# A selective scan whose rows of C, and part of whose B, are spread over the partitions by DMA, with part of the dt·u·B products on GpSimd

**Profiler page.** The page is one execution under the profiler, slowest core; times in us unless marked ns, Lnnn a source line. Parts: engine busy times, 40 slices in busy tenths (PEclk is TensorE's granted clock), DMA queues, the critical chain, the costliest instruction groups (busy, mean ns, idle before and its releaser), DMA issues.

```text
span 1948.9 us, 25273 instructions
## 1 busy us (share of the span) xinstructions
PE 1449.9 (74%) x5768; PEld 772.1 (40%) x5768; DVE 1441.9 (74%) x2052; ACT 1040.0 (53%) x2097; POOL 810.5 (42%) x804
## 2 busy tenths in 40 slices
PE   8767667666667678666666666676759969999959
PEld 4433333333333334333333333333433328569732
DVE  1339999999999963499999999999445462831256
ACT  0656666666666645666666666666234433501124
POOL 0006667666667640266676666766400010000000
PEclk9989999999999999899999999999979986997779
DMA  6000000000000000000000000000100000001000
GB/s 253 1 0 1 1 1 1 1 2 1 1 1 1 0 1 0 1 1 1 1 1 1 2 1 1 1 2 1 46 1 1 1 0 1 1 1 40 1 1 24
DMA packets 3755, 19.16 MB, mean 10 GB/s; under 512 B 1369, under 2 KB 2393, under 8 KB 2649
## 3 DMA queue, kind: packets, MB, share of 16 engines
q1 hardware_dynamic: 3611, 17.60, 2.5%
HBM read 16.47 MB, written 1.13 MB: 9 GB/s over the span
## 4 chain that ended last, share of the span: by engine, by line
PE 34%; DVE 32%; issue 16%; ACT 9%; POOL 7%; DVEq 1%; POOLq 0%; DMA 0%; ACTq 0%
DVE big L1127 12%; DVE big L1153 10%; ACT psum L846 6%; POOL nb L289 5%; PE psum L355 5%; PE psum L661 3%; PE psum L405 2%; PE psum L466 2%; PE psum L481 2%; DVE big L1310 2%; PE psum L651 2%; PE psum L442 2%; PE psum L386 2%; PE psum L677 2%; PE psum L707 2%
## 5 line engine op out<-in xcount | busy, mean ns | idle before, releaser
L1153 DVE TENSOR_TENSOR_SCAN big<-psum,big 128x367 f32<-128x367 f32 x768 | 700.6, 944 | 5.0 <-ACT psum L846 3.4
L289 POOL TENSOR_TENSOR big<-big 128x367 f32<-128x367 f32 x384 | 390.7, 1020 | 416.2 <-DVE big L1153 397.3
L846 ACT ACTIVATE psum<-big,mw 128x367 f32<-128x367 f32 x776 | 440.6, 568 | 136.2 <-DVE big L1153 94.1
L289 POOL TENSOR_TENSOR nb<-big 128x367 f32<-128x367 f32 x384 | 363.2, 946 | 170.1 <-DVE big L1153 162.9
L386 PE MATMUL psum<-big,sel 128*128 128x367 bf16 x386 | 128.4, 333 | 338.0 <-DVE big L1127 332.3
L405 PE MATMUL psum<-nb,cst 128*128 128x367 f32 x768 | 279.0, 480 | 24.1 <-POOL nb L289 24.1
L405 PE MATMUL psum<-big,cst 128*128 128x367 f32 x768 | 283.0, 480 | 0.7
L853 ACT ACTIVATE big<-psum 128x367 f32<-128x367 f32 x386 | 183.3, 475 | 179.2 <-PE psum L393 104.1
L386 PEld LDWEIGHTS psum<-big,sel 128*128 128x128 bf16 x386 | 37.2, 96 | 527.7 <-DVE big L1127 517.3
L1127 DVE TENSOR_TENSOR big<-big,psum 128x734 f32<-128x734 f32 x192 | 172.2, 897 | 8.6 <-PE psum L386 6.1
L1127 DVE TENSOR_TENSOR big<-dtu,psum 128x734 f32<-128x734 f32 x192 | 172.2, 897 | 6.2 <-PE psum L386 5.8
(11 more groups left out here) (220 smaller groups left out, 2111.0 us busy)
## 6 DMA issues: line engine op xcount, KB each, us to landing
big<-in_x SPq DMA_DIRECT2D x4, 2176.0 KB, 18.5
mw<-in_mw SPq DMA_DIRECT2D x2, 852.0 KB, 17.9
big<-in_e SPq DMA_DIRECT2D x1, 1682.5 KB, 7.0
big<-in_e SPq DMA_DIRECT2D x1, 1364.0 KB, 6.6
out_h<-H SPq DMA_DIRECT2D x6, 183.5 KB, 1.9
big<-in_inp SPq DMA_DIRECT2D x1, 1024.0 KB, 16.5
big<-in_mphi SPq DMA_DIRECT2D x1, 768.0 KB, 10.6
big<-in_w SPq DMA_DIRECT2D x1, 289.1 KB
```

The lines of the kernel that those rows point to most:

```text
L289: nc.gpsimd.tensor_tensor(prod[j % 4], HB[:, j, :], csb[n % 2], ALU.mult).then_inc(hc_done, 1)
L846: nc.scalar.activation(decay_bank(si, j), dt_[q][:, half * TC:(half + 1) * TC], ACT.Exp, scale=col(l, M_A + half * NS + n)).then_inc(da_re ...
L1153: nc.vector.tensor_tensor_scan(HB[:, j, :], decay_bank(si, j), dbu[n % 2][:, half * TC:(half + 1) * TC], 0.0 if first else HB[:, j, TC - 1 ...
```

**Timings so far.**

- median of 3 runs: 1957.78 us (1955.2 to 1958.08)
- profiled execution: 1951.05 us, span 1948.9 us
- whole span, busy: PE 1449.9, DVE 1441.9, ACT 1040.0, POOL 810.5 us
- 250 to 690 us (440 us, scan of layer 1): PE 301.17, DVE 432.68, ACT 289.53, POOL 303.25 us; granted clock 1.00
- 780 to 1330 us (550 us, scan of layer 2): PE 373.73, DVE 514.87, ACT 357.65, POOL 357.65 us; granted clock 0.98
- 1330 to 1949 us (619 us, all that follows): PE 521.18, DVE 309.43, ACT 221.07, POOL 53.02 us; granted clock 0.86

**Computes.**

```python
def selective_scan(u, dt, A, Bm, Cm, Dp):          # D = 256 channels, N = 16 states
    dA = jnp.exp(dt[..., None] * A)
    dBu = (dt * u)[..., None] * Bm[:, :, None, :]
    def step(h, inp):
        dA_t, dBu_t, C_t = inp
        h = dA_t * h + dBu_t
        return (h, jnp.einsum('bdn,bn->bd', h, C_t))
    ...
    return ys.swapaxes(0, 1) + u * Dp

ssm = jnp.einsum('btd,ed->bte', u, xproj_w)
dt_r, Bm, Cm = (ssm[..., :R], ssm[..., R:R + N], ssm[..., R + N:])
dt = jax.nn.softplus(jnp.einsum('btr,dr->btd', dt_r, dtproj_w) + dtproj_b)
A = -jnp.exp(A_log)
y = selective_scan(u, dt, A, Bm, Cm, Dp)
y = y * jax.nn.silu(gate)
```

**Change tried.** Each slot's B and C rows (f32) are written to a DRAM scratch once, and rows are read back broadcast to 128 partitions by DMAs issued on SyncE: 16 rows of C (into six buffers) and 7 of B (three buffers) per slot. TensorE's C matmuls and ScalarE's copies of C are gone. B for the other 9 states is still spread by TensorE, now as one f32 matmul with a column of the identity, so the bf16 split (two VectorE pieces, three ScalarE ones) is gone as well. GpSimd makes dt·u·B for the states 2, 4, ..., 14, two states ahead of the C product it makes next; VectorE makes the other nine. One of VectorE's softplus pieces becomes a square on ScalarE, so four pieces are left. The sums of y trail by two states and run over into the next slot, where y is evicted at state 2 and gated at state 3. The decays have four PSUM banks where they had three. The hardware loops are unrolled to 12 slots per layer.

```diff
-PD = 7
-
+PD = 4
+
+VEC_DRIVEN = (0, 1, 3, 5, 7, 9, 11, 13, 15)
+POOL_DRIVEN = (2, 4, 6, 8, 10, 12, 14)
...
 SKIP_AT = 12
-POOL_GATE_AT = 3
-PE_PIECE_AT = (0, 2, 4)
-ACT_PIECE_AT = (1, 2, 4, 6, 4, 7, 5, 7, 8, 9, 10, 11, 12, 13)
-DVE_PIECE_AT = (6, 11, 20, 22, 28, 29, 30)
+EVICT_AT, GATE_AT = 2, 3
+PE_PIECE_AT = (0, 3, 4)
+ACT_PIECE_AT = (3, 5, 6, 5, 6, 6, 7, 7, 8, 8, 9, 11, 11)
+DVE_PIECE_AT = (19, 24, 26, 28)
...
-        bcs = [scan_buffer(184).bitcast(bf16)[:, 0:TC] for _ in range(2)]
+        ssm = [scan_buffer(TC) for _ in range(2)]
...
+        dbup = [hn2[:, 1113 * i + 4:1113 * i + 4 + UW] for i in range(2)]
+        spare_rows = [hn2[:, at:at + TC] for at in (738, 1851, 2230, 2597, 2964, 3343, 3710, 4077)]
+        csb += spare_rows[0:4]
+        bsb, ssm = spare_rows[4:7], ssm + spare_rows[7:8]
...
+        bc_rows = nc.dram_tensor("bc_rows", (3, 2 * NS, TC), fp32).ap()
...
+        def scan_sp(sp, l):
+
+            def save(S):
+                sp.wait_ge(pre_act, 3 * S + 1)
+                sp.dma_start(bc_rows[S % 3], ssm[S % 3][0:2 * NS, :]).then_inc(saved[S % 3], 16)
+
+            save(SLOTS * l)
+            for s in range(SLOTS):
+                S = SLOTS * l + s
+                sp.wait_ge(saved[S % 3], 16 * (S // 3 + 1))
+                for n in range(NS):
+                    if n in POOL_DRIVEN:
+                        g = NP * S + POOL_DRIVEN.index(n)
+                        if g >= 3:
+                            sp.wait_ge(pool_dbu, g - 2)
+                        sp.dma_start(bsb[g % 3], bc_rows[S % 3, n:n + 1, :].broadcast_to([128, TC])
+                                     ).then_inc(bload[g % 3], 16)
+                    g = NS * S + n
+                    if g >= 6:
+                        sp.wait_ge(hc_done, 2 * (g - 5))
+                    sp.dma_start(csb[g % 6], bc_rows[S % 3, NS + n:NS + n + 1, :]
+                                 .broadcast_to([128, TC])).then_inc(cload[g % 6], 16)
+                    if n == 8 and s + 1 < SLOTS:
+                        save(S + 1)
 
...
@@ -276,26 +312,40 @@
 
         def scan_pool(pool, l):
 
-            with pool.Fori(0, 2) as bp:
-                for si in range(6):
-                    s = 6 * bp + si
-                    S = 12 * l + s
-                    for j in range(2 * NS):
-                        n = j // 2
-                        if j % 2 == 0:
-                            pool.wait_ge(ccopied, 193 * l + 16 * s + n + 1 + CR_CC)
-                        pool.wait_ge(y_acc, 32 * S + j - 3 + CR_YACC)
-                        pool.wait_ge(scanned, 32 * S + 2 * l + j + 1 + CR_SCAN)
-                        nc.gpsimd.tensor_tensor(prod[j % 4], HB[:, j, :], csb[n % 2],
+            def gate(S):
+                pool.wait_ge(y_out, 2 * S + 2)
+                g = SG[:, (S % SLOTS) * UW:(S % SLOTS + 1) * UW]
+                nc.gpsimd.tensor_tensor(g, g, y1, ALU.mult).then_inc(gated, 1)
+
+            for s in range(SLOTS):
+                S = SLOTS * l + s
+                for n in range(NS):
+                    if n + 2 in POOL_DRIVEN:
+                        k = POOL_DRIVEN.index(n + 2)
+                        g = NP * S + k
+                        if k == 0:
+                            pool.wait_ge(pre_dve, PD * S + 4)
+                        pool.wait_ge(bload[g % 3], 16 * (g // 3 + 1))
+                        if g >= 2:
+                            S2, m = (S, n - 2) if k >= 2 else (S - 1, POOL_DRIVEN[k - 2])
+                            pool.wait_ge(scanned, 32 * S2 + 2 * m + 2)
+                        nc.gpsimd.tensor_tensor(
+                            dbup[g % 2].rearrange("p (h t) -> p h t", h=2),
+                            dtu[S % 2].rearrange("p (h t) -> p h t", h=2),
+                            bsb[g % 3].unsqueeze(1).broadcast_to([128, 2, TC]),
+                            ALU.mult).then_inc(pool_dbu, 1)
+                    g = NS * S + n
+                    pool.wait_ge(cload[g % 6], 16 * (g // 6 + 1))
+                    for half in range(2):
+                        j = 2 * n + half
+                        if 32 * S + j >= 4:
+                            pool.wait_ge(y_acc, 32 * S + j - 3)
+                        pool.wait_ge(scanned, 32 * S + j + 1)
+                        nc.gpsimd.tensor_tensor(prod[j % 4], HB[:, j, :], csb[g % 6],
                                                 ALU.mult).then_inc(hc_done, 1)
-                        if j == POOL_GATE_AT:
-
-                            pool.wait_ge(y_out, 2 * S + CR_YOUT)
-                            g = big1[:, ds((SLOTS + s) * UW, UW)]
-                            nc.gpsimd.tensor_tensor(g, g, y1, ALU.mult).then_inc(gated, 1)
-            pool.wait_ge(y_out, 24 * (l + 1) + CR_YOUT)
-            g = SG[:, 11 * UW:12 * UW]
-            nc.gpsimd.tensor_tensor(g, g, y1, ALU.mult).then_inc(gated, 1)
+                    if n == GATE_AT and s > 0:
+                        gate(S - 1)
+            gate(SLOTS * l + SLOTS - 1)
 
         @block.gpsimd
...
-        def rep_c(pe, l, s, n, q):
-            pe.wait_ge(ccopied, 193 * l + 16 * s + n + CR_CC)
-            q = (q + n // NS) % 2
-            m = NS + n % NS
-            nc.tensor.matmul(bank(4), sel[:, m:m + 1].broadcast_to([128, 128]),
-                             bcs[q], start=True, stop=True).then_inc(crep, 1)
+        def rep_b(pe, l, s, n):
+
+            S = SLOTS * l + s
+            g = NV * S + VEC_DRIVEN.index(n)
+            if g > 0:
+                pe.wait_ge(dbu_done, g)
+            if n == 0:
+                pe.wait_ge(pre_act, 3 * S + 1)
+            nc.tensor.matmul(bank(2), ident[:, n:n + 1].broadcast_to([128, 128]), ssm[S % 3],
+                             start=True, stop=True).then_inc(brep, 1)
...
+                for n in range(NS):
+                    if n == 0:
+                        rep_b(pe, l, s, 1)
+                    if n + 2 in VEC_DRIVEN:
+                        rep_b(pe, l, s, n + 2)
+                    if n == NS - 2 and s + 1 < SLOTS:
+                        rep_b(pe, l, s + 1, 0)
+                    if n in PE_PIECE_AT and s + 1 < SLOTS:
+                        pre_pe(pe, l, s + 1, PE_PIECE_AT.index(n))
+                    if n >= 2:
+                        sum_state(pe, l, s, n - 2)
+                    elif s > 0:
+                        sum_state(pe, l, s - 1, NS - 2 + n)
+            for n in range(NS - 2, NS):
+                sum_state(pe, l, SLOTS - 1, n)
...
+                nc.scalar.activation(ssm[S % 3], bank(7), ACT.Identity).then_inc(pre_act, 1)
+            elif piece < 3:
+                act.wait_ge(pre_mm, 3 * S + piece + 1)
                 nc.scalar.activation(xdt[:, cols], bank(7), ACT.Identity,
...
-            elif piece < 12:
-
-                act.wait_ge(sp_exp, 2 * p + half + 1)
+            elif piece < 9:
+
+                act.wait_ge(sp_exp, 2 * S + half + 1)
...
-        def decay_bank(si, j):
-
-            return bank((3, 5, 6)[(2 * NS * si + j) % 3])
-
+        def decay_bank(j):
+
+            return bank(3 + j % 4)
+
...
-        def copy_c(act, l, s, n):
-
-            act.wait_ge(crep, 193 * l + 16 * s + n + 1)
-            act.wait_ge(hc_done, 32 * (12 * l + s) + 2 * n - 2 + CR_HC)
-            nc.scalar.activation(csb[n % 2], bank(4), ACT.Identity).then_inc(ccopied, 1)
+        def evict_y(act, S):
+
+            for half in range(2):
+                act.wait_ge(y_acc, 32 * S + 31 + half)
+                if S > 0:
+                    act.wait_ge(gated, S)
+                nc.scalar.activation(y1[:, half * TC:(half + 1) * TC], bank(half),
+                                     ACT.Identity).then_inc(y_out, 1)
...
+                pre_act_piece(act, l, 0, piece)
+            for s in range(SLOTS):
+                S = SLOTS * l + s
+                for n in range(NS):
+                    decay(act, l, s, 2 * n)
+                    decay(act, l, s, 2 * n + 1)
+                    if n == EVICT_AT and s > 0:
+                        evict_y(act, S - 1)
+                    for piece, at in enumerate(ACT_PIECE_AT):
+                        if at == n and s + 1 < SLOTS:
+                            pre_act_piece(act, l, s + 1, piece)
+            evict_y(act, SLOTS * l + SLOTS - 1)
...
-        def pre_dve_piece(dve, l, slot, q, piece):
-
-
-            p = 13 * l + slot
-            b = bcs[q]
-            lo, hi = slice(64, 128), slice(96, 128)
+        def pre_dve_piece(dve, l, slot, piece):
+
+
+            S = SLOTS * l + slot
+            q = S % 2
             if piece == 0:
 
-                dve.wait_ge(bc_cast, 3 * p + 1)
-                dve.wait_ge(pre_act, 3 * p + 2)
-                nc.vector.tensor_tensor(res[lo], ssmf[lo], b[lo], ALU.subtract).then_inc(pre_dve, 1)
+                dve.wait_ge(sp_sq, 2 * S + 2)
+                nc.vector.scalar_tensor_tensor(dt_[q], dt_[q], 1.0 / LEAD - 0.0625 / LEAD ** 4, spl,
```

(173 more changed lines are left out.)

53 lines of the change are left out of this document (26 added, 27 removed).

**Effect.** Slower: a run takes 2.5% more time than it did.

The changed kernel takes 2006.31 us (median; 2004.69 to 2007.41) against 1956.49 us before: the ratio is 1.0249, with a 95% interval of 1.023 to 1.0268. It is slower, where 1879 us were forecast. The profiled execution has a span of 2003.6 us (1948.9 before).

The account below looks back on a forecast made before the run. GpSimd was to bound the scan: 27.8 + 11.4 + 1.6 + 2.7 = 43.5 us a slot, plus 0.7 for waits, 44.2. Saving 24 x (47.5 - 44.2) = 79 us gave 1879 us, range 1845 to 1925.

Parts of the forecast that it names:

- VectorE gives seven products and three dt pieces away: In the scan: seven products of 0.896 us and three pieces leave VectorE, about 9 us a slot.
- GpSimd becomes the pace at 43.5 us a slot: In the scan: 32 products 27.8 us, seven of 734 elements 11.4, gate 1.6, stretch about 2.7.
- VectorE at 38.5 us a slot: In the scan: VectorE's 47.5 us a slot less about 9 us of work taken away.
- charged GpSimd 2.7 us a slot: Four all-SBUF VectorE pieces a slot each stretch the GpSimd product beside them from 0.83 to 1.56 us.
- That row: Earlier kernel's profile row: a VectorE piece with all operands in SBUF stretches the GpSimd product beside it to 1.56 us.
- the waits for y at the slot's edge go: At the slot's edge in the scan: waits for y were to disappear; no separate size given.
- allowed 0.7 us for bunched work: At the slot's end: 0.7 us for waits where VectorE's own work is bunched, making 44.2 us a slot.
- GpSimd's operations of 734 elements: In the scan: seven products moved to GpSimd, 1.613 us each in the profile, about 1.63 with the step, 11.4 us.
- The other side named in the forecast: Scan's broadcast rows: 24 serial transfers a slot, each 2.1 us or more, give 50.4 us, about 2028 us; slower 0.13.

**Why the prediction was wrong.**

The forecast was 1879 us: VectorE gives seven products and three dt pieces away, GpSimd becomes the pace at 43.5 us a slot, and a slot takes 44.2 us instead of 47.5. Measured were 2006.31 us and 51.25 us a slot.

**The main cause.** VectorE makes dt for the next slot in four operations between its scans, and each of them reads two operands from SBUF. The change filled GpSimd, and the first of these pieces, issued while GpSimd was behind with its products, had to wait until GpSimd had done what it could do: it took 6.33 us (median of 24) where it takes 0.92 us with GpSimd idle, and in one slot (issued at 417.89 us) GpSimd's operations joined until 423.57 and it ended 0.78 us after them. With all four pieces reading one operand from PSUM instead, in the same places and with the same waits (dt then has wrong values, so that kernel only serves to price the conflict), they took 0.89 to 0.96 us in the median and the kernel 1860.26 us: the conflict is worth 146 us, more than the whole distance to the forecast (127 us). By its busy time, GpSimd's own stretch is 1.5 us a slot of that, 36 us in 24 slots; the rest goes with VectorE's waits and what hangs on them. A pause of GpSimd for the first piece alone (a wait before its C products of state 8, nothing left out) brought 2006.31 us down to 1929.32 us.

The Trainium skill, "SBUF — State Buffer", section "SBUF: two separate sides", says that a VectorE operation with two SBUF inputs and a GpSimd operation that reads SBUF take a shared port pair by an exclusive lock, held for the whole instruction by whichever starts first, while the other is blocked. The trace agrees that either blocks the other: a GpSimd product took 1.56 us in place of 0.83 where VectorE came first, the first piece 6.33 us in place of 0.92 where GpSimd did, and 0.90 us with an operand in PSUM. It does not agree that the wait is over with the instruction that came first: the piece waited for the GpSimd operation under way and for five more behind it.

**The step that failed: who pays.** The forecast knew of the contention. It saw a GpSimd product stretched from 0.83 to 1.56 us beside such a piece, charged GpSimd 2.7 us a slot for it, and put VectorE's own wait at nothing (a piece at about 0.9 us, VectorE at 38.5 us a slot). That row came from a kernel in which GpSimd waited for a scan 160 times between 250 and 690 us (18 times in the changed one), and the piece found the way free (0.97 us at most). The forecast itself made GpSimd the engine without gaps, and should have asked who waits then: VectorE, and not for one operation but for the 5.4 us until GpSimd had worked off what it had. VectorE came to 45.4 us a slot, and to 38.6 us with the operands in PSUM; GpSimd's stretch was the smaller side, 1.5 us a slot in place of the 2.7 us charged. A row shows who loses a contention under the pace of its own kernel.

**The step that was left out: TensorE's order.** The forecast said that the waits for y at the slot's edge go, and allowed 0.7 us for bunched work. The first did not hold: TensorE was given the next slot's first B row ahead of the sums of state 12, and that row waits for VectorE's product of state 15. When VectorE is late the sums behind it wait as well; GpSimd, which needs their buffers, stood 4.6 us there, and VectorE then waited 3.5 us for the next row. With the row behind the sums the changed kernel took 1922.03 us, 84 us less, though the first piece still took 6.3 us. With both faults out, the row behind the sums and the pieces' operands in PSUM, it took 1788.57 us and 41.05 us a slot. The two add nearly: 146 and 84 us apart, 218 us together.

**What held.** VectorE's products and scans, and GpSimd's operations of 734 elements (1.57 to 1.66 us against 1.613 us forecast), had the lengths that the forecast gave them, and GpSimd does set the pace where nothing holds it: with both faults out it was busy for 358.0 of 370 us. With GpSimd's pause and the row behind the sums together, which leave every value as it is, the kernel took 1843.87 us and 43.60 us a slot, next to the forecast 44.2. That the kernel with the operands in PSUM alone came to 44.06 us a slot, next to the forecast 44.2, is partly chance: the forecast's 2.7 us of stretch were not there, and the 3 us that TensorE's order costs were.

**The other side named in the forecast did not happen.** A broadcast row took 3.1 us to land, but the 23 rows of a slot, 71 us one after the other, overlapped within 51.25 us, and no GpSimd wait in the scan is put down to a DMA.

**What stays open.** TensorE's clock fell to its lower level while TensorE stood (5.1 us), and a B row then took 1.59 us instead of 0.78; the mean granted clock in the scan was 0.87, and 0.98 with both faults out. How much of the loss is the clock's and how much the waits' own was not measured by itself. The clock alone does not order the runs: with only the first piece's operand in PSUM it was 0.84, lower still, and that kernel was 28 us faster than the changed one. Nor was it tested which GpSimd operations a waiting piece must let pass: the third piece, met by a GpSimd that was nearly caught up, got in after the product under way (1.32 us) although GpSimd's records show no gap there.

**What to carry to other kernels.**

When work is moved to GpSimd until it runs without gaps, look at every VectorE operation that reads two operands from SBUF: give it one operand in PSUM, or let GpSimd wait for it at a set place, and count for it the time that GpSimd needs for what it has ready at that point, not one GpSimd operation. A stretch seen in a trace belongs to the pace of that trace; ask which engine comes first after the change. On an engine that works in order, put what waits for the engine most likely to be late behind what others are waiting for.

**What the runs showed of the hardware that was not expected.**

A VectorE operation with two SBUF operands that met a GpSimd with several operations ready got no turn until these were done: 6.33 us in the median in place of 0.92, and in one slot an end 0.78 us after GpSimd's last one. Where GpSimd was nearly caught up, the same form got in between two of its products (1.32 us). Taking the form from the piece that waited only handed the wait to the next one of that form (0.90 us, and then 5.38 us). And a single wait more, on GpSimd, which the change had filled, made the kernel 77 us faster.
